# Queries and keys as two fp32r parts in 48 rows of each partition half, with score pairs in 64-row tiles in layer 0

### What does this kernel compute?

```python
# layer 0; text = the first 1020 tokens, ip = the last 4
scores_t = einsum('bhsd,bhtd->bhst', q, k_t) * attn_scale
probs_t  = softmax(scores_t)
text_out = einsum('bhst,bhtd->bhsd', probs_t, v_t)
qsem     = l2norm(einsum('bhst,bte->bhse', probs_t, text_ehs))
fused    = (q . k_ip) * attn_scale + 0.5 * einsum('bhse,bne->bhsn', qsem, l2norm(ip_ehs))
out      = (text_out + softmax(fused) * mask @ v_ip) @ W_out + b_out + x
# layer 1; text = the first 77 tokens, ip = the other 947, each with a softmax of its own
out = (attend(q, k, v) + attend(q, k_ip, v_ip)) @ Wo.T + bo + x
```

### Which lines change?

Queries and keys are split into two fp32r parts, so three part products suffice: 48 rows, and two or four rows for the maxima. Keys of tokens 0 to 511 lie in partitions 0 to 51, those of 512 to 1023 in partitions 64 to 115, and the queries stand in both halves. A head's chunks are taken in the order 0, 4, 1, 5, 2, 6, 3, 7 (`CHUNK_AT`), so that consecutive scores use different halves of the array's rows. In layer 0, two scores are issued together at every second chunk; in layer 1 one at a time. `AHEAD` falls from 3 to 2. The split takes two VectorE operations where there were three on VectorE and two on GpSimd; the residual gets a place of its own.

```diff
-Q_PARTS = (0, 0, 0, 1, 1, 2)
-K_PARTS = (0, 1, 2, 0, 1, 0)
+Q_PARTS = (0, 0, 1)
+K_PARTS = (0, 1, 0)
+HALF = 64
+CONST_ROW = 48
+CHUNK_AT = (0, 4, 1, 5, 2, 6, 3, 7)
...
-AHEAD = 3
-P_SLOTS = AHEAD + 1
+AHEAD = 2
+P_SLOTS = 4
...
             if n + AHEAD < len(chunks):
-                o.add("score", n + AHEAD)
+                if UNITS[chunks[n + AHEAD][1]][0] == 1:
+                    o.add("score", n + AHEAD)
+                elif n % 2 == 0:
+                    o.add("score", n + AHEAD)
+                    o.add("score", n + AHEAD + 1)
...
-        q_ring = sb("q_ring", [102, RING, GROUP, SQ], BF16)
-        k_ring = sb("k_ring", [102, RING, GROUP, T], BF16)
+        q_ring = sb("q_ring", [HALF + 52, RING, GROUP, SQ], F32R)
+        k_ring = sb("k_ring", [HALF + 52, RING, GROUP, T // 2], F32R)
...
-                    depth = 96 + 3 * (UNITS[u][0] + 1)
+                    row0 = HALF * (n % 2)
+                    rows = slice(row0, row0 + CONST_ROW + 2 * (UNITS[u][0] + 1))
+                    key0 = (CHUNK_AT[c] % 4) * P
...
-                    if n >= 2:
+                    if n >= 2 and UNITS[u][0] == 1:
                         e.wait_ge(s_exp, n - 1)
-                    e.matmul(score[n % 2][0:kk, :], k_ring[0:depth, slot, j, c * P:c * P + kk],
-                             q_ring[0:depth, slot, j, :], start=True, stop=True).then_inc(s_score, 1)
+                    elif n >= 2 and n % 2 == 0:
+                        e.wait_ge(s_exp, n)
+                    e.matmul(score[n % 2][0:kk, :], k_ring[rows, slot, j, key0:key0 + kk],
+                             q_ring[rows, slot, j, :], start=True, stop=True).then_inc(s_score, 1)
...
-                    e.matmul(bg[:, :], q_ring[0:96, slot, j, st * P:(st + 1) * P],
-                             k_ring[0:96, slot, j, half * 512:(half + 1) * 512], start=True, stop=True).then_inc(s_bg, 1)
+                    rows = slice(HALF * half, HALF * half + CONST_ROW)
+                    e.matmul(bg[:, :], q_ring[rows, slot, j, st * P:(st + 1) * P],
+                             k_ring[rows, slot, j, :], start=True, stop=True).then_inc(s_bg, 1)
```

More of the change, by code:

```diff
@@ L93, in plan @@
     now = [0]
[L94 to L99, removed]
+    urgent, bgq, current = deque(), deque(), []
+    done = dict(part=[0, 0], splits=0, vst=0, xout=[0] * NM, ctx=-1, x_in=-1, w=-1)
     def split(u, m, key):
-        settle()
         i = done["splits"]
@@ L105, in split @@
         o.add("split", u, m, key, i)
[L106 to L112, removed]
+        done["part"][i % 2] += 1
+        o.note["qk", u, m] = tuple(done["part"])
     def project(u):
@@ L235, in residual @@
         def residual(m):
-            settle()
-            o.note["residual", u, m] = (done["part"][m % 2], tuple(done["xout"]))
+            o.note["residual", u, m] = done["ctx"]
             o.add("residual", u, m)
-        tasks += [lambda: residual(0), lambda: residual(1)]
+        tasks += [lambda m=m: residual(m) for m in range(NM)]
         tasks += [(ST + 1 if layer == 0 else 1, turn(m)) for m in range(NM)]
@@ L245, in go @@
                 for k in range(NM):
-                    if k == NM - 1:
-                        o.note["finish", u, m] = done["xout"][m % 2]
                     o.add("finish", u, m, k)
@@ L251, in go @@
                 done["ctx"] = job
-                done["xout"][m % 2] += 1
-                if m + 2 < NM:
-                    residual(m + 2)
+                done["xout"][m] += 1
             return go
@@ L289, in plan @@
     first_loads, first_qk, first_v_loads, *first_v = (first_unit[0], first_unit[1:1 + 3 * NM], *first_unit[1 + 3 * NM:])
-    o.add("row_const")
     first_loads()
@@ L356, in plan @@
         o.add("score", n)
-        if n >= LOW_LAG:
-            o.add("low", n - LOW_LAG)
+    for n in range(AHEAD - LOW_LAG):
+        o.add("low", n)
     waiting_l1 = deque()
@@ L393, in hook @@
             passed[0] += 1
-            while later and later[0][0] <= now[0]:
-                later.popleft()[1]()
             slot_no[0] += 1
@@ L485, in cross_attention_pair @@
     v_ready = [16 * sum(v_loads_of[x] for x in range(g % RING, g + 1, RING)) for g in range(len(seq))]
-    row_loads_of = [3 if UNITS[u][0] == 0 else 6 for u, _ in seq]
+    row_loads_of = [4 if UNITS[u][0] == 0 else 8 for u, _ in seq]
     rows_ready = [16 * sum(row_loads_of[x] for x in range(g % RING, g + 1, RING)) for g in range(len(seq))]
@@ L506, in scratch @@
             return nc.dram_tensor(name, shape, dt, kind="Internal").ap()
-        q_scr = scratch("q_scr", (2 * B, 3, D, SQ), BF16)
-        k_scr = scratch("k_scr", (2 * B, 3, D, T), BF16)
+        q_scr = scratch("q_scr", (2 * B, 2, D, SQ), F32)
+        k_scr = scratch("k_scr", (2 * B, 2, D, T), F32)
         v_scr = scratch("v_scr", (2 * B, NT + 1, P, HEADS * VCOLS), F32)
-        row_scr = scratch("row_scr", (6, 2, T), BF16)
+        row_scr = scratch("row_scr", (4, 2, GROUP, T), F32)
         x1_scr = scratch("x1_scr", (B, D, SQ), F32)
@@ L539, in cross_attention_pair @@
         MR = GROUP * ST
-        max_t = sb("max_t", [2 * MR, P])
-        max_r = sb("max_r", [2 * MR, P])
-        max_bf = sb("max_bf", [2 * MR, 2, 3, P], BF16)
+        max_hl = sb("max_hl", [2 * MR, 2, 2, P], F32R)
         ip_scores = sb("ip_scores", [P, 2, ST, HEADS, IP])
@@ L546, in cross_attention_pair @@
         heads_out = [sb(f"heads_out{l}", [P, ST, HEADS, n]) for l, n in enumerate((DH + IP + 1, 2 * DH + 2))]
-        row_const_f = heads_out[1][0:6].rearrange("p s h v -> p (s h v)")[:, 0:2 * T].rearrange("p (l t) -> p l t", l=2)
         first_v_text = heads_out[0].rearrange("p s h v -> p (s h v)")[:, 0:NE * (D + IP)].rearrange("p (c n) -> p c n", c=NE)
-        part_f = sb("part_f", [P, 2, SQ])
-        part_r = sb("part_r", [P, 2, SQ])
-        part_bf = sb("part_bf", [P, 2, 3, SQ], BF16)
+        part = sb("part", [P, 2, 2, SQ], F32R)
         v_f = sb("v_f", [P, 2, D + IP])
@@ L565, in cross_attention_pair @@
         o_t = ctx_flat[:, HS * IP + SQ:HS * IP + SQ + NM * SQ].rearrange("p (m s) -> p m s", m=NM)
-        x_res, x_out = part_r, part_f
+        x_res = ctx_flat[:, HS * IP + SQ + NM * SQ:HS * IP + SQ + 2 * NM * SQ].rearrange("p (m s) -> p m s", m=NM)
         bank = {name: psum(name) for name in ("acc0", "acc1", "acc2", "acc3", "score0", "score1", "av0", "spare")}
@@ L571, in cross_attention_pair @@
         av0 = bank["av0"]
-        s_row_f = sem("row_const_loaded")
-        s_row_cast = sem("row_const_cast")
         s_row_scr = sem("row_scr_stored")
@@ L590, in cross_attention_pair @@
         s_vout = [sem(f"v_stored{i}") for i in range(2)]
-        s_res = [sem(f"residual_loaded{i}") for i in range(2)]
-        s_xout = [sem(f"x_out_stored{i}") for i in range(2)]
+        s_res = [sem(f"residual_loaded{i}") for i in range(NM)]
+        s_xout = [sem(f"x_out_stored{i}") for i in range(NM)]
         s_score = sem("score_in_psum")
@@ L604, in cross_attention_pair @@
         s_low = [sem("prob_lo_dve"), sem("prob_lo_pool")]
[L605 to L608, removed]
+        s_hi = sem("split_hi_done")
+        s_lo = sem("split_lo_done")
         s_v1 = sem("v_hi_done")
@@ L637, in cross_attention_pair @@
         vc_nth = {key: i for i, key in enumerate([key for key in v_nth if UNITS[key[1]][0] == 0])}
-        res_nth, res_free, x1_done = {}, {}, {}
-        res_seen, res_before, x_stored = [0, 0], [None, None], [0, 0]
+        close_nth = {}
         out_side_free, side_job, rows_at = {}, [None, None], dict.fromkeys(("text", "image0", "image1", "av"), 0)
@@ L644, in cross_attention_pair @@
             if kind == "residual":
[L645 to L654, removed]
+                close_nth.setdefault(s[1], len(close_nth))
             elif kind == "turn_head":
@@ L748, in _ @@
                             e.wait_ge(s_free, note["head", n]["av0"] + 1)
-                    weights = v_ring[0:kk, slot, c, j * VCOLS:(j + 1) * VCOLS]
+                    weights = v_ring[0:kk, slot, CHUNK_AT[c], j * VCOLS:(j + 1) * VCOLS]
                     e.matmul(av0[0:VCOLS, :], weights, prob_hi[0:kk, ps, :], start=first, stop=False)
@@ L767, in _ @@
                         e.matmul(text[0:M, :], v_ring[0:TEXT1, slot, NT, vc], prob_hi[0:TEXT1, ps, :], start=True, stop=False)
-                    e.matmul(image[0:M, :], v_ring[:, slot, c, vc], prob_hi[:, ps, :], start=first, stop=False)
+                    e.matmul(image[0:M, :], v_ring[:, slot, CHUNK_AT[c], vc], prob_hi[:, ps, :], start=first, stop=False)
                     e.wait_ge(s_low[on_pool[n]], low_nth[n])
@@ L771, in _ @@
                         e.matmul(text[0:M, :], v_ring[0:TEXT1, slot, NT, vc], prob_lo[0:TEXT1, ps, :], start=False, stop=True)
-                    e.matmul(image[0:M, :], v_ring[:, slot, c, vc], prob_lo[:, ps, :], start=False, stop=last).then_inc(s_main, 1)
```

(103 more changed lines are left out.)

### What did one profiled run look like?

One profiled execution on the slowest core, in us unless ns is written; L12 is line 12 of the kernel. 1 busy time (PEld: TensorE's weight loads), 2 busy tenths in 40 slices (PEclk: granted clock), 3 DMA queues, 4 the chain that ended last, 5 costly groups with the idle time before them and its releaser, 6 DMA issues.

```text
span 3860.4 us, 44608 instructions
## 1 busy us (share of the span) xinstructions
PE 3678.0 (95%) x15176; PEld 2187.5 (57%) x15176; DVE 1995.7 (52%) x4444; ACT 1692.1 (44%) x3468; POOL 816.7 (21%) x648
## 2 busy tenths in 40 slices
PE   6999999999999999999999999999999999877897
PEld 3566666665666665555665565555566655533332
DVE  4443443443433355544555565655555465656885
ACT  0232333342232345544543444444444554534786
POOL 2110000100101013122222111212211121244564
PEclk8999999999999999999999999999999999998898
DMA  4210100102251112121451111112144111139120
GB/s 157 64 60 23 45 32 25 33 26 77 49 60 66 34 46 56 30 83 40 50 85 41 42 46 45 50 27 84 45 37 34 24 34 32 30 97 71 42 57 17
DMA packets 342788, 192.77 MB, mean 50 GB/s; under 512 B 248072, under 2 KB 306264, under 8 KB 342558
## 3 DMA queue, kind: packets, MB, share of 16 engines
q1 hardware_dynamic: 342564, 189.92, 23.2%
HBM read 135.15 MB, written 53.92 MB: 49 GB/s over the span
## 4 chain that ended last, share of the span: by engine, by line
PE 79%; ACT 7%; DVE 6%; issue 3%; DMA 2%; SPq 1%; POOL 0%; POOLq 0%; ACTq 0%; DVEq 0%
PE acc L731 15%; PE acc L732 15%; PE acc L735 15%; PE score L710 5%; PE spare L783 5%; PE av L750 4%; PE av L751 4%; PE spare L831 3%; ACT prob L966 3%; PE spare L879 2%; ACT prob_hi L969 2%; PE acc L772 2%; PE spare L811 1%; DMA v_scr<-v_stage 1%; PE acc L768 1%
## 5 line engine op out<-in xcount | busy, mean ns | idle before, releaser
L966 ACT ACTIVATE prob<-score 128x512 f32<-128x512 f32 (+1 forms) x1280 | 768.1, 600 | 2046.5 <-PE score L710 2040.3
L731 PE MATMUL acc<-tok_hi,prob_hi 128*128 128x512 f32 (+1 forms) x2560 | 1286.5, 503 | 4.3 <-DVE part_f L1041 1.7
L732 PE MATMUL acc<-tok_lo,prob_hi 128*128 128x512 f32 (+1 forms) x2560 | 1015.2, 397 | 0.0
L735 PE MATMUL acc<-tok_hi,prob_lo 128*128 128x512 f32 (+1 forms) x2560 | 1007.4, 394 | 7.0 <-DVE prob_lo L1030 7.0
L969 ACT ACTIVATE prob_hi<-score 128x512 fp32r<-128x512 f32 (+1 forms) x1280 | 764.5, 597 | 0.0
L1030 DVE TENSOR_TENSOR prob_lo<-prob,prob_hi 128x512 fp32r<-128x512 f32 x880 | 648.6, 738 | 138.1 <-ACT prob_hi L969 136.8
L1259 POOL TENSOR_TENSOR prob_lo<-prob,prob_hi 128x512 fp32r<-128x512 f32 x400 | 519.6, 1311 | 842.5 <-ACT prob_hi L969 842.3
L731 PEld LDWEIGHTS acc<-tok_hi,prob_hi 128*128 128x128 f32 (+1 forms) x2560 | 498.0, 195 | 123.0 <-issue 49.2
L735 PEld LDWEIGHTS acc<-tok_hi,prob_lo 128*128 128x128 f32 (+1 forms) x2560 | 481.6, 188 | 116.2 <-DVE prob_lo L1030 7.7
L732 PEld LDWEIGHTS acc<-tok_lo,prob_hi 128*128 128x128 f32 (+1 forms) x2560 | 488.0, 191 | 93.7 <-issue 9.6
L710 PE MATMUL score<-q_ring,k_ring 102*128 102x512 bf16 (+2 forms) x1280 | 502.3, 393 | 20.1 <-ACT prob_hi L969 11.9
(11 more groups left out here) (198 smaller groups left out, 3250.5 us busy)
## 6 DMA issues: line engine op xcount, KB each, us to landing
k_ring<-k_scr SPq DMA_DIRECT2D x480, 64.0 KB
ctx_t<-in_ctxT SPq DMA_DIRECT2D x8, 2048.0 KB, 10.9
q_ring<-q_scr SPq DMA_DIRECT2D x480, 32.0 KB
v_scr<-v_stage SPq DMA_DIRECT2D x32, 410.0 KB
v_ring<-v_scr SPq DMA_DIRECT2D x40, 328.0 KB
k_scr<-part_bf SPq DMA_DIRECT2D x32, 384.0 KB, 2.5
v_scr<-v_stage SPq DMA_DIRECT2D x32, 330.0 KB
v_ring<-v_scr SPq DMA_DIRECT2D x80, 132.0 KB
```

The costliest lines, as they stand in the source:

```text
L731: e.matmul(acc[st][:, :], prob_hi[0:kk, ps, cols], tok_hi[0:kk, c, :], start=first, stop=False)
L732: e.matmul(acc[st][:, :], prob_hi[0:kk, ps, cols], tok_lo[0:kk, c, :], start=False, stop=False)
L735: mm = e.matmul(acc[st][:, :], prob_lo[0:kk, ps, cols], tok_hi[0:kk, c, :], start=False, stop=last)
L966: e.activation(prob[0:kk, es, :], bank_s[0:kk, :], ACT.Exp, scale=SCALE)
```

### How long did it take before?

| what | value |
|---|---|
| median of three runs | 3860.66 us (3854.93 to 3861.78) |
| the profiled execution's own time; its span | 3862.18 us; 3860.4 us |
| busy share of the span: PE, PEld, DVE, ACT, POOL | 95%, 57%, 52%, 44%, 21% |
| the chain that ended last, by engine | PE 79%, ACT 7%, DVE 6%, issue 3%, DMA 2% |
| score matmul, L710 | 1280 of 393 ns mean |
| max matmul into the bank `spare`, L783 (others go to other banks) | 916 of 393 ns mean |
| first mix matmul, L731; second, L732 | 2560 of 503 ns mean; 2560 of 397 ns mean |
| `prob` and `prob_hi` on ACT, L966 and L969 | 1280 of 600 ns; 1280 of 597 ns |
| `prob_lo` on DVE, L1030; on POOL, L1259 | 880 of 738 ns; 400 of 1311 ns |
| DMA share of the 16 engines, hardware queue | 23.2% |

### What was expected?

TensorE's order was taken to bound layer 0, ScalarE and waits to matter in layer 1. Layer 0's max matmuls (130 to 190 us), pairs' gain eaten, and layer 1 (40 to 100) gave about +230: 4090 us, range 3890 to 4200.

### Faster or slower?

New time over old: 1.153, so slower.

The kernel after took 4448.15 us (median of 4 runs, 4431.21 to 4466.94) against 3857.97 us of the kernel before: ratio 1.153, 95% interval 1.1478 to 1.1583, or 590 us more. The profiled execution took 4431.21 us.

The account below looks back on a forecast made before the run.

Parts of the forecast that it names:

- TensorE's order bounds layer 0: Layer 0: matmuls are on for 74.33 of 75.00 us, so the VectorE, GpSimd and split operations removed are mostly off the path.
- a visit (or trip) to 64 rows: 64-row work among 128-row work: 0.2 to 0.3 us lost going in and out, 130 to 190 us for layer 0's 640.
- The row it was read from: Trace's only 64-row step: 0.81 us without a load before it and before the next 128-row load, against 0.29 us.
- visits eat what the pairs win: Layer 0: 320 side-by-side score pairs save at most 74 us, but going in and out of 64 rows costs 65 to 95.
- in layer 1 much of the visits' cost hides in existing waits: Layer 1: existing waits hide much; with two chunks of lookahead and late layer-0 pairs, 40 to 100 us are added.
- The rival that was named: Entering a 64-row matmul costs nothing: 74 us gained, less some 20 in layer 1, about 3805 us; chance of faster 0.18.

### Why the prediction missed

The main cause is the mix of 64-row and 128-row work on TensorE. With every 64-row matmul that the change brought made full height again, and everything else of the change kept, the kernel took 3939 us instead of 4448: about 520 of the 590 us went, each set against the kernel before as timed beside it. The largest part is the max matmul. In the kernel before, with only its rows cut from 96 to 48, the time rose by 237 us; in the kernel after, with only its rows raised to 112, it fell from 4448 to 4129 us.

- Said: TensorE's order bounds layer 0, so that the saved VectorE and GpSimd work is off the path. Right: both work less in the trace after (100 and 180 us), and the first stage, of layer 0 alone, is as long as before once none of the change's 64-row tiles is left, 1368.7 against 1368.2 us.
- Said: a visit (or trip) to 64 rows, from 128-row work and back, stops the weight loads from running ahead, and costs 0.2 to 0.3 us. Right in kind, too small in size: three matmuls around a visit took 1.07 us where 0.69 would do, so 0.38 us, and with the maxima at full height again the first stage was 110 us shorter, 0.34 us for each of its 320 max matmuls. The row it was read from showed a whole visit of a projection (called the only such place; the closing projection, L946, has one too), and how its loads 0.43 us apart give 0.2 to 0.3 us was not worked out. Nor did the estimate add that the fp32r load of the max matmul itself, 0.18 us where bf16 takes 0.09, would lie open; with bf16 operands a visit took 0.29 us. For layer 0's 640 max matmuls 130 to 190 us were forecast; 0.34 to 0.38 us each make some 220 to 240. The Trainium skill's page "TensorEngine Tiling (Array Packing)", section Key Properties, has the rule, "Changing tiling mode (not just tile) drains the TensorE". The trace agrees, with 0.36 us before a 48-row weight load in which none other runs.
- Said: visits eat what the pairs win. Right, and more than eaten: the pairs do run side by side, two scores in one 0.50 us, but with entry and exit a pair takes 0.64 us against 0.46 for two full-height scores, 0.18 x 320 = 58 us lost by the trace and 45 by the run with the pairs at full height.
- Said: in layer 1 much of the visits' cost hides in existing waits, and with the lookahead and a late start of layer 0's pairs it comes to 40 to 100 us. This is the step that failed. Two chunks of lookahead in the kernel before cost 54 us, of which 43 us are TensorE's waits for GpSimd's subtraction, while the first stage stayed as long; and layer 1's scores in 64 rows cost 146 us: 200 together, before any of its max matmuls is counted. By the two profiles layer 1 lost some 250 us in all, an estimate: 145 in the last stage, of layer 1 alone, and some 100 of the 287 in the mixed stage, when each of layer 0's 23 groups there is given the 8 us by which a group of the first stage grew (137 over 17). Little was free to hide it in. In the profile before, a chunk's two exponentials take 600 + 597 ns of ScalarE, and the chunk below has 0.91 us of TensorE's time, so some 0.3 us were left, by these rows; one visit takes that up (1.24 us), and TensorE was busy for 602 of the last stage's 670 us, before for 425 of 524.
- Not thought of: the granted clock. In the last stage it fell from 0.90 to 0.72, and came back to 0.92 in the run that kept only layer 0's pairs in 64 rows.

What a layer-1 chunk takes of TensorE is seen in the timeline of PE, from one max matmul (L783 before, L754 after) to the next, with a score (L680) and two `av1` matmuls (L738, L742) between: first in the kernel before at the higher level of the clock, then in the kernel after at the higher and at the lower:

```profile
3639.96 0.38 PE L783 MATMUL av<-k_ring,q_ring 96*128 96x512 bf16 x1
...
3640.87 0.39 PE L783 MATMUL acc<-k_ring,q_ring 96*128 96x512 bf16 x1
```

```profile
4026.98 0.49 PE L754 MATMUL spare<-k_ring,q_ring 48*128 48x512 f32 x1
4027.32 0.40 PE L680 MATMUL score<-q_ring,k_ring 52*128 52x512 f32 x1
4027.64 0.42 PE L738 MATMUL acc<-prob_hi,v_ring 128*33 128x512 f32 x1
4027.90 0.39 PE L742 MATMUL acc<-prob_lo,v_ring 128*33 128x512 f32 x1
4028.22 0.50 PE L754 MATMUL av<-k_ring,q_ring 48*128 48x512 f32 x1
```

```profile
4060.43 0.79 PE L754 MATMUL spare<-k_ring,q_ring 48*128 48x512 f32 x1
4061.03 0.62 PE L680 MATMUL score<-q_ring,k_ring 52*128 52x512 f32 x1
4061.58 0.63 PE L738 MATMUL acc<-prob_hi,v_ring 128*33 128x512 f32 x1
4062.01 0.63 PE L742 MATMUL acc<-prob_lo,v_ring 128*33 128x512 f32 x1
4062.57 0.79 PE L754 MATMUL av<-k_ring,q_ring 48*128 48x512 f32 x1
```

The chunk goes from 0.91 to 1.24 us with one trip for the max and the score, and to 2.14 us where the clock is low as well. At 4280.09 us of the kernel after a max and a score start together, as the scores of a pair do, and that chunk takes 1.13 us.

The rival that was named, entry into a tile at no cost, would have given 3805 us; it fell when the maxima alone, cut to 48 rows in the kernel before, cost 237 us.

### What carries over to other kernels?

Before putting a matmul with few rows between full-height ones, look in the trace for a place that already does so, and count what it costs from a matmul before to a matmul after, with the weight load of the new operand type laid open, times the number of places. Two matmuls side by side save at most one matmul, here 0.23 us, while a trip cost 0.3 to 0.4 us; by these figures such a pair would pay only where several come on one trip, which no run tried. A stage that shows waits is not a stage in which added work is free: sum up the serial time of one round of it first.

### What did the runs show of the hardware?

- The rows of the operand alone make such a visit: cutting a max matmul from 96 to 48 rows, same columns and type, cost 237 us, with no other line changed. A matmul of 77 rows is none: behind it (L737 at 4033.45 us of the kernel after) the next 128-row matmul starts 0.25 us later.
- Two scores in different halves of the rows ran in one 0.50 us. The Trainium skill's page "TensorE: Matmul & The Clock Gate", section The mechanism, says that tiles in different row groups of the array overlap. The trace agrees with this row.
- In layer 1's last stage the granted clock went down to 0.50, the 1.2 GHz level, for stretches in the kernel after. A stretch from 4038 to 4046 us:

```profile
4030.00:4038.00 8.00, 7.20 (x20) 2.47 (x19) 5.52 (x14) 5.47 (x11) 3.59 (x4) 0.76 0.01 3
4038.00:4046.00 8.00, 8.00 (x19) 3.01 (x18) 3.77 (x9) 4.05 (x8) 2.98 (x3) 0.50 0.37 97
```

Just before it fell, TensorE had run layer-1 chunks with a change of tile in and out of each, and then waited 0.80 us for VectorE's row of maxima; about 1.4 us after that wait the matmuls were at the lower level. With the maxima alone in 48 rows, in the kernel before, the last stage stayed at 0.89 and took 561.5 us (524.4 before). The low clock goes with the trips of layer 1's scores: with the maxima at full height in the kernel after, the mean granted clock of the whole span was 0.961 to 0.970, and with those scores at full height too 0.981 to 0.983 (0.92 in the last stage). But the runs do not tell how much of the last stage's 145 us is the clock and how much the trips themselves.
